# A 1x1 convolution on x tiles of 128 partitions, with the modes' width transform as a second pass

## The chip, the cores and the metric

The kernel runs on all 8 cores of one Trainium2 chip. Each core takes two of the sixteen images and works alone; nothing is exchanged. The metric is the device time of the slowest core, in microseconds. A core has TensorE (matrix multiply, an array of 128 x 128 cells that can be used as several smaller tiles at once), VectorE, ScalarE, POOL (GpSimd) and SP (SyncE, which here issues most of the DMAs). Matmuls read SBUF and write PSUM, which has 128 partitions of eight banks with 512 fp32 values each.

## The reference, cut to what matters

Two layers on x of shape (16, 64, 256, 256), fp32. The first is a Fourier layer, the second a Walsh-Hadamard layer.

```python
# layer 0
x_ft = jnp.fft.rfft2(x, axes=(-2, -1))
top = jnp.einsum('bixy,ioxy->boxy', x_ft[:, :, :16, :16], w1)
bot = jnp.einsum('bixy,ioxy->boxy', x_ft[:, :, H - 16:, :16], w2)
x_spec = jnp.fft.irfft2(out_ft, s=(H, W), axes=(-2, -1))   # out_ft: top and bot, else 0
x_loc = jnp.einsum('oi,bixy->boxy', conv_w, x) + conv_b[None, :, None, None]
h = jax.nn.gelu(x_spec + x_loc + x, approximate=False)
...                                                        # group norm over 32 groups
# layer 1
f = fwht(fwht(x, axis=-1), axis=-2)
f = jnp.einsum('oc,bchw->bohw', Wq, f)
f = jnp.sign(f) * jnp.maximum(jnp.abs(f) - T, 0.0)
return ifwht(ifwht(f, axis=-1), axis=-2) + x
```

The sum `x_spec + x_loc + x` is the convolution stage of the kernel: for each output row a product over 64 input channels (the weights with the identity added, so that `+ x` comes with it) and a product over 32 kept modes of that row (16 cosines, 16 sines) with a table along the width.

## The kernel before

**Stages.** `modes()` first reads both images and transforms them to the kept modes (16 loads of 2 MB, lines 188 to 315), loads the mode weights and multiplies by them (line 290). Then `images()` runs, for each of the two images: the convolution stage with gelu and the statistics, the group norm with a 128 x 128 product that mixes channels ("mix", line 715), and 32 steps (two channels each) of four Walsh-Hadamard products: fwd_w (line 730), fwd_h (737), inv_h (746), inv_w (755), with the threshold between them on ScalarE, VectorE and POOL. The steps of an image run as a pipeline, and its last ones already contain the first units of the next image's convolution.

**A convolution unit** is four rows of the upper and of the lower half image (`f`), 1024 values on each of 128 PSUM partitions, one slot of two banks; there are four slots and 32 units an image. Line 677 multiplies for each row and half 96 partitions of weights (64 of the channels, 32 of that row's modes, kept side by side in the upper half of the image's memory, so the 64 channels' weights stand there 256 times) with 96 partitions of x and of the width table. Each matmul writes 64 PSUM partitions, so the two halves use two column tiles of the array. x comes in loads of two rows and both halves, 256 KB, onto 64 partitions (line 566); eight buffers, three of which are shared with tiles of the steps (`gathered`, `sign`, `soft`). A load waits until the unit that read its buffer is out of TensorE.

**Rows units** (`modes_to_rows`, line 648) make the rows' modes out of the kept modes: 16 matmuls of 64 partitions into 32 columns, whose result ScalarE or VectorE copies (lines 574, 576) into the upper memory. There are four quarters with four such units each; the first quarter is made ahead, the others between conv units.

**What each handover copies.** VectorE and POOL write the convolution weights again for the second image (`copy_conv`, line 412), and VectorE writes the width table into the three shared buffers (`copy_basis`, line 879).

**Order of the work.** It is written out by hand: `schedule()` lists the units of all kinds in TensorE's order with the slot of each, and the other engines walk the same list. A semaphore per slot counts "full" (TensorE done) and another "copied" (the reader done). SP issues its DMAs in program order; behind the last y store of an image stand the loads of x from the ninth on.

## Time and profile before

| | us |
|---|---|
| median of 3 runs | 1039.44 (1031.95 to 1107.98) |
| profiled execution, span of the slowest core (core 5) | 1060.6 |
| the same execution, all cores | 1018.3 to 1060.6 |
| TensorE busy in it | 897.5 (85%) |
| ScalarE, VectorE, POOL busy | 659.9, 530.8, 324.5 |
| conv matmuls of image 0, of image 1 (core 5) | 248.78 to 329.41, 644.00 to 736.96 |

The profile shows no time of the execution outside the span. The page slices the span into 40 parts and gives busy shares in tenths; the DMA digit is the mean busy share of 16 DMA engines, PEclk the clock granted to TensorE in tenths of full speed (2.4 GHz). A row of a timeline gives the start, the time that the merged instructions take together, the engine, the line, the tiles, the count, and in brackets the idle time before with what ended it. An fp32 matmul stands as two instructions in the rows of the trace.

### The profile page before, as it was taken

The page shows a single profiled execution, that of the slowest core. Times are in us where ns is not written, and L with a number is a line of the kernel's source. Part 1 is how long each engine was busy: PE and PEld are TensorE (multiplying, and loading weights), DVE is VectorE, ACT ScalarE, POOL GpSimd, SP SyncE. Part 2 cuts the span into 40 slices and gives each one's busy share as a digit, 9 for nine tenths or more (in the row PEclk, how much of TensorE's full clock was granted, in tenths as well). Part 3 has the DMA queues.
Part 4 walks back from the last instruction along what each step waited for, and adds up shares of the span by engine and source line. Part 5 has one row for each costly group of instructions (what it writes and reads, how often), then busy time and mean ns, then how long its engine had stood idle before and what let it go on. Part 6 is the DMA issues. An engine that isn't in the chain of part 4 may idle for free.

```text
span 1060.6 us, 18762 instructions; the slowest of 8 cores (1018.3 to 1060.6 us)
## 1 busy us (share of the span) xinstructions
PE 897.5 (85%) x7876; PEld 745.0 (70%) x7876; DVE 530.8 (50%) x712; ACT 659.9 (62%) x697; POOL 324.5 (31%) x210
## 2 busy tenths in 40 slices
PE   2778841458996997999999998897998899999996
PEld 1333311446654996999999986563998799999996
DVE  0211121024544663666677775545464466677775
ACT  0112210124666964888999984564883788999993
POOL 0000101100000000665677776000000456677774
PEclk9989875878998887788999999999787688999999
DMA  7999999948995771244455565997664044455554
GB/s 215 298 273 271 271 197 208 211 100 177 200 204 142 316 253 46 80 140 140 150 161 164 160 180 161 200 201 138 280 257 139 20 139 140 141 160 160 160 160 154
DMA packets 88450, 190.09 MB, mean 179 GB/s; under 512 B 11792, under 2 KB 15408, under 8 KB 86320
## 3 DMA queue, kind: packets, MB, share of 16 engines
q1 hardware_dynamic: 78016, 170.88, 57.2%
q0 software_dynamic: 4224, 16.78, 7.9%
q10 hardware_dynamic: 6128, 1.25, 0.7%
q8 instruction: 63, 1.03, 0.4%
q14 instruction: 19, 0.16, 0.1%
HBM read 120.44 MB, written 68.44 MB: 178 GB/s over the span
## 4 chain that ended last, share of the span: by engine, by line
PE 63%; DMA 7%; DVE 3%; ACT 3%; issue 1%; SPq 0%; DVEq 0%
PE psum L730 13%; PE psum L715 12%; PE psum L755 12%; PE psum L746 11%; PE psum L677 6%; PE psum L737 6%; PE psum L648 3%; DMA gathered<-x 3%; DMA soft<-x 2%; DMA sign<-x 1%; ACT image L767 1%; ACT along_w L831 1%; DMA xin<-x 1%; ACT gathered L838 1%; DVE st L920 0%
## 5 line engine op out<-in xcount | busy, mean ns | idle before, releaser
L867 POOL TENSOR_TENSOR soft<-soft,sign 128x1024 f32<-128x1024 f32 x64 | 137.4, 2146 | 527.9 <-ACT soft L835 527.9
L551 POOL TENSOR_TENSOR freq<-soft 128x512 f32<-128x512 f32 x128 | 160.4, 1274 | 5.0
L755 PE MATMUL psum<-wht_full,along_h 128*128 128x128 f32 x1024 | 139.5, 294 | 10.2 <-DVE along_h L991 10.1
L715 PE MATMUL psum<-mix,image 128*128 128x128 f32 x1024 | 139.7, 311 | 5.4 <-ACT image L767 5.1
L730 PEld LDWEIGHTS psum<-wht_full,gathered 128*128 128x128 f32 x992 | 130.3, 209 | 18.7 <-issue 16.6
L715 PEld LDWEIGHTS psum<-mix,image 128*128 128x128 f32 x1024 | 139.1, 226 | 5.7 <-issue 5.2
L755 PEld LDWEIGHTS psum<-wht_full,along_h 128*128 128x128 f32 x1024 | 132.8, 206 | 11.6 <-issue 11.6
L730 PE MATMUL psum<-wht_full,gathered 128*128 128x128 f32 x992 | 136.6, 296 | 0.8 <-ACT gathered L838 0.7
L746 PE MATMUL psum<-wht_full,freq 128*128 128x128 f32 x1024 | 132.9, 286 | 0.0
L746 PEld LDWEIGHTS psum<-wht_full,freq 128*128 128x128 f32 x1024 | 127.1, 202 | 0.5 <-issue 0.4
L838 ACT ACTIVATE gathered<-image 128x1024 f32<-128x1024 f32 x62 | 126.3, 2037 | 0.0
L907 DVE BATCH_NORM_STATS2 resid<-image 128x6 f32<-128x512 f32 x128 | 82.0, 685 | 80.3 <-ACT image L777 75.8
L777 ACT ACTIVATE image<-psum,channel_cols 128x1024 f32<-128x1024 f32 (+1 forms) x66 | 71.7, 1089 | 79.9 <-PE psum L677 79.9
L954 DVE TENSOR_TENSOR soft<-psum,thr 128x1024 f32<-128x1024 f32 x64 | 78.4, 1225 | 60.1 <-ACT psum L827 60.1
L238 PE MATMUL psum<-image,fwd_h 128*64 128x512 f32 x256 | 71.3, 705 | 42.7 <-DMA image<-x 42.7
L677 PE MATMUL psum<-xin,image 128*64 128x256 f32 x640 | 84.7, 396 | 9.1 <-DMA xin<-x 6.0
L737 PE MATMUL psum<-along_w,wht 128*128 128x512 f32 x256 | 80.0, 438 | 10.5 <-DVE along_w L964 10.5
L990 DVE TENSOR_TENSOR along_h<-first_t,psum 128x512 f32<-128x512 f32 x64 | 44.0, 688 | 86.2 <-ACT first_t L856 86.2
L964 DVE TENSOR_TENSOR along_w<-psum,along_w 128x1024 fp32r<-128x1024 f32 x64 | 78.0, 1218 | 14.8 <-ACT along_w L831 14.6
L979 DVE SCALAR_TENSOR_TENSOR resid<-psum,resid 128x1024 f32<-128x1024 f32 x63 | 76.7, 1218 | 8.4 <-PE psum L755 6.6
L307 ACT ACTIVATE rows<-psum 128x512 f32<-128x512 f32 x32 | 19.1, 597 | 96.6 <-PE psum L238 96.6
L238 PEld LDWEIGHTS psum<-image,fwd_h 128*64 128x64 f32 x256 | 22.4, 158 | 80.3 <-issue 51.6
(75 smaller groups left out, 1062.9 us busy)
## 6 DMA issues: line engine op xcount, KB each, us to landing
image<-x SPq DMA_DIRECT2D x16, 2048.0 KB, 27.5
resid<-normed SPq DMA_DIRECT2D x126, 256.0 KB, 3.8
y<-resid SPq DMA_DIRECT2D x63, 512.0 KB, 2.9
normed<-image SPq DMA_DIRECT2D x12, 2048.0 KB, 6.8
xin<-x SPq DMA_DIRECT2D x80, 256.0 KB, 7.8
image<-w_re POOLq DMA_DIRECT2D x4, 2048.0 KB, 20.2
image<-w_im POOLq DMA_DIRECT2D x4, 2048.0 KB, 21.3
gathered<-x SPq DMA_DIRECT2D x16, 256.0 KB, 8.5
```

Of the source, the lines that this page charges most:

```text
L238: mm = pe.matmul(psum[NPP * j:NPP * j + NPP, 2 * n + u, :], fwd_h[:, s, :], xin[:, g % BUFS, c0:c0 + 2, W * s:W * s + W], start=(s == 0), ...
L551: engine.tensor_tensor(freq[:, i % 2, s], part[:, :, 0], part[:, :, 1], op).then_inc(freq_made, 1)
L677: mm = pe.matmul(psum[C * f:C * f + C, 2 * slot + r // 2, W * (r % 2):W * (r % 2) + W], upper[:, at:at + C], x_bufs[j % X_BUFS][:, f, row, :],
L715: mm = pe.matmul(psum[:, bank + q // 4, P * (q % 4):P * (q % 4) + P], image[:, at:at + P], k["mix"][:, :], start=True, stop=True)
L730: mm = pe.matmul(psum[:, bank + o, at:at + P], rows_of, k["wht_full"][:, :], start=True, stop=True)
L737: mm = pe.matmul(psum[:, bank + o, :], k["wht"][:, :], along_w[:, part, 512 * o:512 * o + 512], start=(part == 0), stop=(part == 1))
L746: mm = pe.matmul(psum[:, bank + o, H * t + P * s:H * t + P * s + P], freq[:, i % 2, s, o, P * t:P * t + P], k["wht_full"][:, :], start=Tru ...
L755: mm = pe.matmul(psum[:, bank + o, W * r + P * s:W * r + P * s + P], along_h[:, s, o, r::2], k["wht_full"][:, :], start=True, stop=True)
L838: act.activation(gathered.rearrange("p o m r -> p m o r"), mixed[:, :, 2 * step + 2:2 * step + 4, :], ACT.Copy).then_inc(step_gathered, 1)
L867: pool.tensor_tensor(part, part, sign[:, i % 2, :], ALU.mult).then_inc(soft_made, 1)
L907: op = dve.bn_stats(parts[:, 2 * i + q, :], image[:, at:at + 512])
L954: dve.tensor_tensor(put, over, k["thr"][:, :].unsqueeze(1).broadcast_to([P, 2, 2 * W]), ALU.subtract).then_inc(copied[SLOT_OF["fwd_h"]], 1)
```

## The change

x is also given in a second layout, `x_conv`, in which one unit of the convolution is 128 partitions with 4 KB each: the two row pairs of the unit on partitions 0 to 63 and 64 to 127 (`g`), both halves `f` side by side. A load is now one unit, 512 KB. The weights stand once, on both partition halves, and need not be copied again; the width table stands four times 32 partitions. Units are made in pairs. The first pass multiplies 64 channels (four 64 x 64 array tiles: `g` picks the rows, `f` the columns, 512 columns of x each, start of the accumulation). The second pass adds the modes' part for both units: 32 modes into 64 outputs, 256 columns, eight 32 x 64 tiles. Each of the four 32-partition groups of rows holds the modes for one of four PSUM banks, which is why `modes_to_rows` now writes 32 x 4 partitions, four units in all, ahead of the convolution. `copy_conv` and `copy_basis` are gone.

```diff
-    quarter = ROW_UNITS // QUARTERS
     for k in range(CONV_AHEAD, ROW_UNITS):
-        unit("conv", k, (CONV_AHEAD + len(units)) % SLOTS)
-        n = k % quarter - CONV_AHEAD
-        if k < ROW_UNITS - quarter and 0 <= n < SPEC_UNITS:
-            unit("rows", SPEC_UNITS * (k // quarter + 1) + n, (CONV_AHEAD + len(units)) % SLOTS)
+        unit("conv", k, k % SLOTS)
...
-            (STEPS + 1, "inv_w"): [("next_conv", 0, 0)], (STEPS + 1, "inv_h"): [("next_conv", 1, 1)]}
+            (STEPS + 1, "inv_h"): [("next_conv", 0, 0), ("next_conv", 1, 1)]}
...
-            q = X_ROWS * W
-            sp.dma_start(x_bufs[j % X_BUFS][0:C].rearrange("p f r w -> p f (r w)"),
-                         x_c[index, :, :, q * j:q * j + q]).then_inc(x_in[j % X_BUFS], 16)
+            sp.dma_start(x_bufs[j % X_BUFS].rearrange("p f q -> p (f q)"),
+                         x[index, j]).then_inc(x_in[j % X_BUFS], 16)
...
                 for o in range(ROWS_O):
-                    for h in range(2):
...
-                        mm = pe.matmul(put[:, :, :, o],
-                                       kept[half, :, :, :, ROWS_O * u + o].rearrange("p j r a -> p (j r a)"),
-                                       rows_h[:, quarter], start=True, stop=True)
+                    for q in range(BANKS):
+                        for h in range(2):
+                            half = slice(HALF * h, HALF * h + HALF)
+                            put = psum[NY * q:NY * q + NY, 2 * slot + h, :].rearrange("p (n o) -> p n o", o=ROWS_O)
+                            rows_q = k["inv_h"][half, :].rearrange("p (f u q e) -> p q u e f", f=2, q=BANKS, e=2)
+                            mm = pe.matmul(put[:, :, o],
+                                           kept[half, :, :, :, ROWS_O * i + o].rearrange("p j r a -> p (j r a)"),
+                                           rows_q[:, q], start=True, stop=True)
...
-                    for f in range(2):
-                        at = P * (ROWS * i + r) + C * f
-                        mm = pe.matmul(psum[C * f:C * f + C, 2 * slot + r // 2, W * (r % 2):W * (r % 2) + W],
-                                       upper[:, at:at + C], x_bufs[j % X_BUFS][:, f, row, :],
-                                       start=True, stop=True)
-                mm.then_inc(full[slot], 1)
+            def convolve(b, i):
+                slots = [count(b, "conv", i + n)[0] for n in range(PAIR)]
+                for n in range(PAIR):
+                    pe.wait_ge(*slot_free(b, "conv", i + n))
+                    pe.wait_ge(x_in[(i + n) % X_BUFS], 16 * (b * (ROW_UNITS // X_BUFS) + (i + n) // X_BUFS + 1))
+                    for g in range(2):
+                        half = slice(C * g, C * g + C)
+                        for f in range(2):
+                            pe.matmul(psum[C * f:C * f + C, 2 * slots[n] + g, :], k["conv"][half, :],
+                                      x_bufs[(i + n) % X_BUFS][half, f, :], start=True, stop=False)
+                if i == 0:
+                    for u in range(SPEC_UNITS):
+                        pe.wait_ge(*in_sbuf(b, "rows", u))
+                for row in range(2):
+                    for q in range(BANKS):
+                        group = slice(NY * q, NY * q + NY)
+                        for f in range(2):
+                            mm = pe.matmul(psum[C * f:C * f + C, 2 * slots[q // 2] + q % 2, W * row:W * row + W],
+                                           spec_rows[group, 4 * (i // PAIR) + 2 * row + f, :],
+                                           k["inv_w"][group, :], start=False, stop=row == 1)
+                        if row == 1 and q % 2 == 1:
+                            mm.then_inc(full[slots[q // 2]], 1)
...
-                    for n in range(VECTOR_COPIES, CONV_COPIES):
-                        copy_conv(pool, k, n).then_inc(conv_by_pool, 1)
...
-                        for n in range(SHARED):
-                            copy_basis(n)
```

The order of instructions, first at the start of image 0's convolution on TensorE. L648 (before) and L620 (after) are the rows units, L677 the conv units before, L635 and L645 the first and the second pass. Counts here are matmuls, of which the trace shows two instructions each. Before:

```order
L648 MATMUL psum<-inv_h,kept 32x2x32 x64
L677 MATMUL psum<-xin,image 64x256 x20
L677 MATMUL psum<-gathered,image 64x256 x4
L648 MATMUL psum<-inv_h,kept 32x2x32 x16
L677 MATMUL psum<-sign,image 64x256 x4
L677 MATMUL psum<-soft,image 64x256 x4
L648 MATMUL psum<-inv_h,kept 32x2x32 x16
```

and with the change:

```order
L620 MATMUL psum<-inv_h,kept 32x64 x256
L635 MATMUL psum<-xin,conv 64x512 x8
L645 MATMUL psum<-inv_w,image 64x256 x16
L635 MATMUL psum<-xin,conv 64x512 x8
L645 MATMUL psum<-inv_w,image 64x256 x16
```

All 256 matmuls of an image's rows now stand ahead of its first conv unit, and a pair of units is 8 + 16 matmuls where two units were 16.

Second, TensorE at the handover from image 0's steps to image 1, from the last fwd_h (L737, now L706) on; inv_h is L746 (now L715), inv_w L755 (now L724). Before:

```order
L737 MATMUL psum<-along_w,wht 128x512 x4
L648 MATMUL psum<-inv_h,kept 32x2x32 x16
L755 MATMUL psum<-wht_full,along_h 128x128 x8
L648 MATMUL psum<-inv_h,kept 32x2x32 x32
L746 MATMUL psum<-wht_full,freq 128x128 x8
L648 MATMUL psum<-inv_h,kept 32x2x32 x16
L755 MATMUL psum<-wht_full,along_h 128x128 x8
L677 MATMUL psum<-xin,image 64x256 x8
L746 MATMUL psum<-wht_full,freq 128x128 x8
L677 MATMUL psum<-xin,image 64x256 x8
L755 MATMUL psum<-wht_full,along_h 128x128 x8
```

and with the change:

```order
L706 MATMUL psum<-along_w,wht 128x512 x4
L620 MATMUL psum<-inv_h,kept 32x64 x64
L724 MATMUL psum<-wht_full,along_h 128x128 x8
L620 MATMUL psum<-inv_h,kept 32x64 x128
L715 MATMUL psum<-wht_full,freq 128x128 x8
L620 MATMUL psum<-inv_h,kept 32x64 x64
L724 MATMUL psum<-wht_full,along_h 128x128 x8
L715 MATMUL psum<-wht_full,freq 128x128 x8
L635 MATMUL psum<-xin,conv 64x512 x8
L645 MATMUL psum<-inv_w,image 64x256 x16
L724 MATMUL psum<-wht_full,along_h 128x128 x8
```

The rows units there hold four times as many matmuls, and both first conv units stand as one pair ahead of the last inv_w.

Third, VectorE at the same handover: L979 (now L933) adds the residual to inv_w's result, L990 and L991 (now L939 and L940) make `along_h` for inv_w. Before:

```order
L979 SCALAR_TENSOR_TENSOR resid<-psum,resid 128x1024
L990 TENSOR_TENSOR along_h<-first_t,psum 128x512
L991 TENSOR_TENSOR along_h<-first_t,psum 128x512
L412 COPY image<-conv 96x2048
L979 SCALAR_TENSOR_TENSOR resid<-psum,resid 128x1024
L879 COPY gathered<-xin 64x1024
L879 COPY sign<-xin 64x1024
L879 COPY soft<-xin 64x1024
L990 TENSOR_TENSOR along_h<-first_t,psum 128x512
L991 TENSOR_TENSOR along_h<-first_t,psum 128x512
L979 SCALAR_TENSOR_TENSOR resid<-psum,resid 128x1024
```

and with the change:

```order
L933 SCALAR_TENSOR_TENSOR resid<-psum,resid 128x1024
L939 TENSOR_TENSOR along_h<-first_t,psum 128x512
L940 TENSOR_TENSOR along_h<-first_t,psum 128x512
L933 SCALAR_TENSOR_TENSOR resid<-psum,resid 128x1024
L939 TENSOR_TENSOR along_h<-first_t,psum 128x512
L940 TENSOR_TENSOR along_h<-first_t,psum 128x512
L933 SCALAR_TENSOR_TENSOR resid<-psum,resid 128x1024
```

Nothing of VectorE stands between the last steps' own operations any more.

## Rows read from the trace of the kernel before

**Rows 1.** The page's head and its DMA digits, 40 slices of the span.
```profile
span 1060.6 us, 18762 instructions; the slowest of 8 cores (1018.3 to 1060.6 us)
...
DMA  7999999948995771244455565997664044455554
```

**Rows 2.** The page's chain of work that ended last, by engine.
```profile
PE 63%; DMA 7%; DVE 3%; ACT 3%; issue 1%; SPq 0%; DVEq 0%
```

**Rows 3.** Table by stretch: length, five engines' busy us, PEclk, DMA share, GB/s.
```profile
39.00:117.00 78.00, 62.23 (x277) 25.28 (x276) 9.32 (x40) 15.23 (x30) 0.00 (x0) 0.91 0.99 277
184.00:196.00 12.00, 8.64 (x296) 8.05 (x284) 0.00 (x0) 3.49 (x9) 2.58 (x2) 1.00 1.03 208
258.00:288.00 30.00, 29.50 (x416) 19.80 (x414) 14.28 (x23) 20.14 (x19) 0.00 (x0) 1.00 1.06 199
...
345.00:355.00 10.00, 9.73 (x73) 9.52 (x73) 7.58 (x12) 9.57 (x13) 0.00 (x0) 0.81 0.85 342
345.00:405.00 60.00, 59.73 (x448) 59.52 (x448) 38.54 (x60) 44.33 (x55) 0.00 (x0) 0.81 0.76 272
660.00:720.00 60.00, 55.62 (x713) 34.63 (x709) 30.51 (x48) 36.34 (x35) 0.00 (x0) 1.00 1.04 200
```

**Rows 4.** DMA issues by line: count, KB each, median us to landing.
```profile
xin<-x SPq DMA_DIRECT2D x80, 256.0 KB, 7.8
```

**Rows 5.** Timeline of TensorE, two pieces of image 0's convolution stage.
```profile
279.35 1.95 PE L677 MATMUL psum<-xin,image 128*64 128x256 f32 x16
281.22 1.15 PE L648 MATMUL psum<-inv_h,kept 64*32 64x64 f32 x32
282.30 1.95 PE L677 MATMUL psum<-xin,image 128*64 128x256 f32 x16
...
291.62 2.30 PE L677 MATMUL psum<-xin,image 128*64 128x256 f32 x16 [0.30 <-DMA xin<-x]
294.23 1.08 PE L677 MATMUL psum<-xin,image 128*64 128x256 f32 x8 [0.30 <-DMA xin<-x]
```

**Rows 6.** Timeline of TensorE in `modes()`: height and width transforms, then the mode product.
```profile
26.72 3.70 PE L238 MATMUL psum<-image,fwd_h 128*64 128x512 f32 x16 [1.53 <-DMA image<-x]
30.36 1.08 PE L264 MATMUL psum<-cols,fwd_w 128*32 128x264 f32 x4
...
210.27 3.86 PE L290 MATMUL psum<-image,kept_modes 128*6 128x64 f32 x127 [5.15 <-issue]
219.85 11.39 PE L290 MATMUL psum<-image,kept_modes 128*6 128x64 f32 x387 [5.72 <-issue]
```

**Rows 7.** Table by stretch: the first burst of L290 in rows 6.
```profile
210.30:214.10 3.80, 3.80 (x127) 3.55 (x128) 3.41 (x3) 1.56 (x4) 0.00 (x0) 0.50 1.03 214
```

**Rows 8.** Timeline of TensorE, start and end of image 0's convolution stage.
```profile
240.22 5.92 PE L648 MATMUL psum<-inv_h,kept 64*32 64x64 f32 x123 [8.97 <-DMA kept<-mixed_modes]
...
248.78 6.01 PE L677 MATMUL psum<-xin,image 128*64 128x256 f32 x40 [1.53 <-DVE image L574]
...
328.35 1.06 PE L677 MATMUL psum<-soft,image 128*64 128x256 f32 x8
```

**Rows 9.** Timeline of TensorE: the handover, and the end of image 1's convolution.
```profile
631.23 1.15 PE L648 MATMUL psum<-inv_h,kept 64*32 64x64 f32 x32
...
641.95 2.12 PE L755 MATMUL psum<-wht_full,along_h 128*128 128x128 f32 x16 [1.02 <-DVE along_h L991]
...
653.51 2.90 PE L755 MATMUL psum<-wht_full,along_h 128*128 128x128 f32 x16 [3.71 <-DVE along_h L991]
...
735.90 1.06 PE L677 MATMUL psum<-soft,image 128*64 128x256 f32 x8
```

**Rows 10.** Timeline of VectorE at the handover: the last basis copy.
```profile
649.68 2.37 DVE L879 COPY soft<-xin 64x1024 f32<-64x1024 f32 x1
```

**Rows 11.** Timeline of ScalarE and VectorE behind image 0's last conv unit.
```profile
329.45 1.26 ACT L777 ACTIVATE image<-psum,channel_cols 128x512 f32<-128x512 f32 x2 [1.11 <-PE psum L677]
330.17 1.28 DVE L907 BATCH_NORM_STATS2 resid<-image 128x6 f32<-128x512 f32 x2 [0.51 <-ACT image L777]
```

115 lines of the change are left out of this document (34 added, 81 removed).

## The prediction

> **What bounds the kernel now.** I read the page's head first: the slowest core spans 1060.6 us, and the DMA digits stand at 9 in the forward transform and again in the two convolution stages [rows 1]. The chain gives TensorE 63% and DMA 7% [rows 2], an average over stages with different limits, so next came the table by stage [rows 3]. In both convolution stages (258 to 288 and 660 to 720 us) the 16 DMA engines are busy all the time (share 1.04 to 1.06) and move only 199 to 200 GB/s, with TensorE at clock 1.00 (2.4 GHz). In the forward transform (39 to 117 us) they are as full, 0.99, yet move 277 GB/s. The mode weights, at 184 to 196 us, fill them too, at 208 GB/s. What sets the slow two apart from the fast one is the destination: x in the convolution and the weights land on 64 partitions, the images of the transform on 128. Rows of x are read in pieces of 2 KB by both x loads, so the size of a piece does not explain it. The timeline agrees: with a rows unit behind it a conv unit comes every 2.95 us (279.35 to 282.30), 1.87 of which are its own; with none behind it, it comes after 2.61 us (291.62 to 294.23), the rest being waits for x [rows 5]. So loads bound the stage: 32 units of 512 KB at 200 GB/s are 84 us; conv matmuls stretch from 248.78 to 329.41, 80.6 us, and the first eight loads lie before them [rows 8].
>
> **The change, part by part.**
>
> *Loads.* A load now fills 128 partitions with 524,288 B, one per unit. I take 277 GB/s, the full-DMA row with 128 partitions [rows 3]: 1.89 us a unit. Bounds: no gain, 200 GB/s or 2.6 us; and 342 GB/s or 1.53 us, the best ten microseconds of the mix stage, mostly stores, with DMA at 0.85. The eight buffers now hold eight units instead of four. By the Trainium skill (HBM Reference, Specifications) a core has some 358 GB/s, and the estimate by that figure would be 987 us, since TensorE would then set the ends; no row here shows a read at that rate.
>
> *Matmuls.* An fp32 matmul is two instructions. Alone on its tile, one of 264 columns takes 0.23 us (four in 1.08 with a mean of 0.39: 1.08 - 0.39 over three), 0.87 ns a column [rows 6]. The 16 of L238, on two column tiles, take 3.70 us, where 512 columns alone would be 16 x 0.446 = 7.1: two run at once. The 127 of L290, on four column tiles, take 3.86 us at clock 0.50 (1.2 GHz) [rows 6, 7]: 30 ns each where 64 columns alone would take 111, so 3.7 at once. The next 387 take 29.4 ns each at a higher mean clock: I read this as the least that an instruction with its weight load costs. The two row tiles of L648 overlap too: 32 instructions in 1.08 us (281.22 to 282.30) are 34 ns each, where one alone is 56 [rows 5]. So tiles of different rows and of different columns run at once; four and eight together I take from these parts.
>
> First pass, per pair of units: 16 instructions of 512 columns on four tiles, 16 x 0.446 / 4 = 1.78 us. Second pass: 32 of 256 columns on eight tiles, 32 x 0.223 / 8 = 0.89, by the floor of 29.4 ns 0.94. Two changes of tile size: the cycle of 2.95 us holds 16 x 0.1075 + 32 x 0.0294 = 2.66 of work (107.5 ns: half of 0.215 for 256 columns, as two run at once), so two changes cost 0.29. A pair: 3.0 us, 1.5 a unit, against 1.89 for its load. ScalarE needs 1.26 and VectorE 1.28 a unit [rows 11]. The loads stay the bound, by a small margin.
>
> *Modes to rows.* An image still has 512 such instructions: now all at its start, before 128 there and 384 between conv units. At 29.4 ns they take 15.1 us, from 240.22 to 255.3 (conv units started at 248.78 [rows 8]). Loads cover this: eight units, 4.2 MB, need 15.1 us, and even those that start only at 240.22 are in by 255.3.
>
> *Image 0.* Pair 0 ends at 255.3 + 3.0 + 0.5 (the last copy of rows lies mostly beside the first pass) = 258.8, when loads 8 and 9 may go. The 24 loads left take 45.4 us, the first issue and the last landing some 2.5 (my choice; 7.8 with eight queued is the row [rows 4]), the rest of the last pair 2.1: conv ends at 308.8 instead of 329.41. TensorE alone would end at 258.8 + 15 x 3.0 = 303.8.
>
> *The tail.* The two units of a pair come out together, so ScalarE and VectorE have one unit more behind the last matmul. That is 1.26 + 1.28 [rows 11], of which about 1 overlaps: 1.6 us. Image 0 saves 20.6 - 1.6 = 19.0.
>
> *The handover to image 1.* TensorE is free at 631.23 [rows 9]. Behind it now stand rows 0 (128 x 29.4 ns, 3.8 us), a transform of 16 instructions (2.1), rows 1 and 2 (7.6), a transform, rows 3 (3.8), two transforms, pair 0 (3.0) and the last transform L755: 631.23 + 15.2 + 10.5 + 3.0 = 659.9, where it ended at 656.41 before. The basis copies on VectorE, the last of them until 652.05 [rows 10], had held that L755 up by 3.7 us; they are gone, and the weight copies on VectorE and POOL too. I count this at nothing more, since the longer rows take the place. With L755's result copied (1.2) pair 1 has its slots and SP, which stores y first, reaches the next loads: 661.2. Eight units are in by then. (The five loads ahead of one load of the residual are now 2.6 MB, 9.5 us at 277 GB/s, where 1.3 MB at 200 took 6.6: up to 2.9 us in one step, left to the range.) 661.2 + 45.4 + 2.5 + 2.1 = 711.2 instead of 736.96: 25.8, less 1.6 of tail, 24.2. TensorE alone would end at 661.5 + 45 = 706.5.
>
> *Edits with one answer.* The copies of the forward stage's end and the constants lie beside DMA-bound work: nothing. Some 0.1 MB more of constants is 0.4 us.
>
> **The sum.** 19.0 + 24.2 = 43.2 us; on the profiled span of 1060.6, which is all of its time that the profile shows, 1017. The median of the runs shown, 1039.44, is 2.0% below that span. The cores of this one execution spread from 1018.3 to 1060.6 [rows 1], and the timed runs lie inside. What is saved is load time, so it carries over in microseconds: 1039.4 - 43.2 = **996 us**.
>
> **The rivals.**
>
> *Tiles in order* (ends slower). The two instructions of an fp32 matmul share a tile. If the second held back every tile behind it, two would run at once and never four: a pair is then 16 x 0.223 + 32 x 0.112 + 0.29 = 7.4 us. Image 0's conv ends at 255.3 + 16 x 7.4 = 374, image 1's at 665 + 15 x 7.4 = 776; with the tails that is 46 and 41 us later, 1126 us. It decides from about 4.5 us a pair on (255.3 + 16 x 4.5 = 327). Against it: L238 issues four instructions for one tile, then four for the other, which in order would allow 1.33 at once; the row gives 1.9, and L290 3.7. For it: no row has row and column tiles together. By the Trainium skill (TensorE: Matmul & The Clock Gate, Part 3) matmuls start and end strictly in program order; by that rule this rival would hold, and the rows of L238 and L290 speak against it. 7%.
>
> *Loads no faster* (because of the pitch in memory or the other cores, not the partitions): 24 x 2.6 = 62.4 us instead of 45.4, 17 us less saved in each image: 43.2 - 34 = 9, 1030 us. Against it: the weights, from another tensor with other strides but also onto 64 partitions, show 208 GB/s. 12%.
>
> *The clock of the mix.* The mix, dense for 60 us, was granted 0.81 [rows 3]. If the conv stage now is too, a pair is 2.19 + 1.16 + 0.29 = 3.64 us and TensorE bounds it: 258.8 + 54.6 = 313.4 and 661.5 + 54.6 = 716.1, 34 us saved, 1006 us. 14%. Changes of tile size at twice the price come out alike: 10%.
>
> *Loads above 277.* At 342 GB/s TensorE sets both ends, 303.8 and 706.5: 53 us saved, 987. This I count within the forecast, which has 57%.
>
> **How the numbers follow.** Forecast, clock and tile-size cases are faster (81%); loads that are no faster end within 2%, which is about what a measurement of this kernel can tell from no change; the order case is slower. I give 0.80, 0.12 and 0.08. The forecast's own range is 982 to 1008. The range for 8 in 10 leaves out the order case and the outer ends of the clock: 976 to 1032.
>
> **What would show it.** In the conv stages a DMA share near 1 at some 277 GB/s, a first pass of 1.8 us and a second of 0.9 to 1 per pair, and TensorE waiting for x; the first conv matmul at 255, the ends near 309 and 711. Wrong would be pairs of over 4 us without a wait (order), 200 GB/s at full DMA (loads), 0.81 in the stage (clock), or a stretch from 631 to 662 that is longer.

## The result, and the profile after

The changed kernel takes 1001.9 us (median of four runs, 999.06 to 1002.58), the kernel before on the same chip 1035.7: a ratio of 0.968 with a 95% interval of 0.965 to 0.971, or about 34 us (30 to 36). On another chip it was 1026.1 against 1059.8 us, 0.965 (0.955 to 0.976). The medians are over all runs and the ratios over the faster of the two states in which executions come, so the two need not agree to the last digit.

The page of the changed kernel, head, DMA digits, instruction queue, chain by engine and the loads of x (name, count, KB each, us to landing); they answer to [rows 1, 2, 4]:

```profile
span 999.5 us, 19653 instructions; the slowest of 8 cores (983.1 to 999.5 us)
...
DMA  8999999994486576055555557594763155555544
...
q8 instruction: 67, 1.10, 0.5%
...
PE 59%; ACT 6%; DMA 5%; issue 3%; DVE 3%; SPq 0%; ACTq 0%; DVEq 0%
...
xin<-x_conv SPq DMA_DIRECT2D x40, 512.0 KB, 8.8
```

The queue q8 carries instruction code. A load of twice the bytes lands 8.8 us after its issue, where it was 7.8. DMA's share of the chain fell from 7% to 5%, and "issue" rose from 1% to 3%. That second number, time in which an engine of the chain waited for nothing that the profile shows, is where part of the expected gain went. The spans themselves don't give the size of the change: 1060.6 less 999.5 is 61 us, since in that one execution of the kernel before six cores passed a stretch behind the convolution of image 0 at clock 0.81 [rows 3], the slowest one also behind that of image 1 (0.81 from 760 to 810 us). Such a stretch costs a core 15 to 19 us in either kernel, and in the execution after it no core had one.

The table by stretch (columns as in [rows 3]) of the changed kernel, core 0: the rows and the cold start of pair 0, then convolution of image 0 and of image 1:

```profile
249.00:276.00 27.00, 13.99 (x560) 9.43 (x560) 2.45 (x2) 3.33 (x3) 0.00 (x0) 0.50 0.45 144
276.00:300.00 24.00, 24.00 (x396) 8.98 (x392) 19.34 (x32) 17.19 (x17) 0.00 (x0) 1.00 0.89 285
...
660.00:675.00 15.00, 13.43 (x228) 4.73 (x224) 11.85 (x20) 8.93 (x9) 0.00 (x0) 1.00 0.99 323
```

Where DMA is full (0.99) it now moves 323 GB/s, against 199 to 200 in the same stage before. And TensorE is busy for all 24 us of the second row, with DMA at 0.89: it has become the bound of image 0's stage.

The timeline of TensorE in the changed kernel, core 0 (start, length, line, operation, count, idle before and what ended it); L620 are the rows, L635 the first pass, L645 the second:

```profile
248.95 2.06 PE L620 MATMUL psum<-inv_h,kept 64*32 64x64 f32 x123 [10.26 <-DMA kept<-mixed_modes]
256.75 2.12 PE L620 MATMUL psum<-inv_h,kept 64*32 64x64 f32 x128 [5.74 <-issue]
262.94 2.12 PE L620 MATMUL psum<-inv_h,kept 64*32 64x64 f32 x128 [4.08 <-issue]
266.95 2.13 PE L620 MATMUL psum<-inv_h,kept 64*32 64x64 f32 x128 [1.88 <-issue]
270.40 0.43 PE L620 MATMUL psum<-inv_h,kept 64*32 64x64 f32 x5 [1.32 <-issue]
270.76 3.69 PE L635 MATMUL psum<-xin,conv 64*64 64x512 f32 x16
274.38 1.89 PE L645 MATMUL psum<-inv_w,image 32*64 32x256 f32 x32
276.20 1.95 PE L635 MATMUL psum<-xin,conv 64*64 64x512 f32 x16
278.08 1.12 PE L645 MATMUL psum<-inv_w,image 32*64 32x256 f32 x32
279.13 1.09 PE L635 MATMUL psum<-xin,conv 64*64 64x512 f32 x8
...
606.18 1.65 PE L620 MATMUL psum<-inv_h,kept 64*32 64x64 f32 x105
611.88 0.68 PE L620 MATMUL psum<-inv_h,kept 64*32 64x64 f32 x23 [4.05 <-issue]
...
635.01 1.12 PE L645 MATMUL psum<-inv_w,image 32*64 32x256 f32 x32
639.23 2.12 PE L724 MATMUL psum<-wht_full,along_h 128*128 128x128 f32 x16 [3.10 <-DVE along_h L940]
```

Three things are to be read here. A warm pair starts every 2.93 us (276.20 to 279.13): four tiles, then eight, do run at once. The rows come in bursts of 128 instructions that take 2.12 us, 16.6 ns each and at granted clock 0.50 (1.2 GHz), but between the bursts TensorE stands for 1.3 to 5.7 us "<-issue"; from the first row to the last it is 21.9 us. And the last transform L724 waits 3.10 us for VectorE.

Put together by stage, from the same timelines of all eight cores (means, us). *Start*: last mode product to first row. *Rows*: first to last. *Conv 0*: last row to the end of image 0's convolution. *Pair 0*: first row of image 1 to the end of its pair 0 (before: of unit 1). *Image 1*: end of image 0's last width transform, 4.5 us ahead of that first row, to the end of image 1's convolution. Before, rows were spread over the stage, so rows and conv 0 are one number there.

| kernel | start | rows | conv 0 | rows + conv 0 | pair 0 | image 1 |
|---|---|---|---|---|---|---|
| before, two profiles | 8.8, 8.8 | | | 87.4, 86.3 | 18.9, 18.6 | 109.1, 108.6 |
| changed, two profiles | 9.7, 9.7 | 21.5, 20.5 | 49.9, 49.3 | 71.4, 69.9 | 27.9, 27.1 | 85.7, 83.8 |
| halves of the partitions | 9.0 | 23.3 | 63.5 | 86.8 | 29.1 | 100.6 |
| halves of the columns | 9.4 | 20.4 | 50.9 | 71.3 | 27.4 | 85.6 |
| late loads, image 0 | 9.1 | 16.3 | 53.2 | 69.5 | 27.1 | 85.0 |
| half the rows' instructions | 9.8 | 13.4 | 49.2 | 62.6 | 18.4 | 76.7 |
| ScalarE's order | 9.5 | 21.1 | 49.1 | 70.2 | 27.4 | 81.5 |
| spread loads, image 1 | 9.2 | 21.7 | 49.6 | 71.3 | 22.0 | 80.0 |
| three edits | 15.7 | 16.5 | 49.0 | 65.6 | 22.4 | 76.5 |
| two edits | 9.6 | 20.7 | 49.1 | 69.7 | 21.4 | 75.5 |
| three edits, loads earlier | 9.7 | 17.5 | 49.1 | 66.7 | 21.3 | 75.6 |

By the means of the two profiles of each kernel the change saves 16.2 us in image 0 and 24.1 in image 1. The mix starts 9.1 us behind the last convolution matmul instead of 7.5, which costs 1.6 twice, and the start costs 0.9. That leaves 16.2 + 24.1 - 3.2 - 0.9 = 36.2 us, and 34.7 where the forward stage ends 1.5 us later, as in the second pair of profiles. Measured were 34 us on either chip by the medians, and 37 on the second by its ratio. The spans of the cores that passed both images without the clock of 0.81 agree: four of them take 1018.0 us on average in the second profile of the kernel before and four 984.0 in that of the changed one, 34.0 less.

### The profile page after: what moved, and what is told of

Its sections match the earlier page's. It is cut to its first block, busy times and chain, and to the rows that moved or that the text cites. A ratio compares the mean times of both kernels' runs of the same rounds, so it can differ in the third digit from the quotient of the medians.

```text
span 999.5 us, 19653 instructions; the slowest of 8 cores (983.1 to 999.5 us)
## 1 busy us (share of the span) xinstructions
PE 814.7 (82%) x8388; PEld 649.9 (65%) x8388; DVE 501.2 (50%) x690; ACT 623.5 (62%) x673; POOL 311.3 (31%) x204
## 4 chain that ended last, share of the span: by engine, by line
PE 59%; ACT 6%; DMA 5%; issue 3%; DVE 3%; SPq 0%; ACTq 0%; DVEq 0%
PE psum L699 14%; PE psum L724 13%; PE psum L715 11%; PE psum L706 6%; PE psum L684 6%; PE psum L635 5%; PE psum L645 3%; ACT image L736 3%; DMA normed<-image 2%; PE psum L620 2%; DMA gathered<-x_conv 1%; DMA xin<-x_conv 1%; ACT image L784 1%; ACT along_w L800 1%; ACT gathered L807 1%
## 5 line engine op out<-in xcount | busy, mean ns | idle before, releaser
L724 PE MATMUL psum<-wht_full,along_h 128*128 128x128 f32 x1024 | 136.5, 288 | 8.7 <-DVE along_h L940 8.7
L699 PEld LDWEIGHTS psum<-wht_full,gathered 128*128 128x128 f32 x992 | 120.5, 198 | 24.6 <-issue 24.3
L724 PEld LDWEIGHTS psum<-wht_full,along_h 128*128 128x128 f32 x1024 | 129.2, 201 | 10.1 <-issue 10.1
L699 PE MATMUL psum<-wht_full,gathered 128*128 128x128 f32 x992 | 129.7, 286 | 1.1 <-ACT gathered L807 1.0
L715 PE MATMUL psum<-wht_full,freq 128*128 128x128 f32 x1024 | 127.1, 278 | 0.0
L684 PE MATMUL psum<-mix,image 128*128 128x128 f32 x1024 | 119.6, 280 | 7.2 <-ACT image L736 5.1
L684 PEld LDWEIGHTS psum<-mix,image 128*128 128x128 f32 x1024 | 118.3, 197 | 8.3 <-issue 5.2
L715 PEld LDWEIGHTS psum<-wht_full,freq 128*128 128x128 f32 x1024 | 121.5, 195 | 0.2
L912 DVE TENSOR_TENSOR soft<-psum,thr 128x1024 f32<-128x1024 f32 x64 | 78.4, 1225 | 49.2 <-ACT psum L796 49.2
L746 ACT ACTIVATE image<-psum,channel_cols 128x1024 f32<-128x1024 f32 (+1 forms) x66 | 68.2, 1084 | 46.1 <-PE psum L645 46.1
L939 DVE TENSOR_TENSOR along_h<-first_t,psum 128x512 f32<-128x512 f32 x64 | 44.0, 688 | 97.0 <-ACT first_t L825 97.0
L865 DVE BATCH_NORM_STATS2 resid<-image 128x6 f32<-128x512 f32 x128 | 78.7, 682 | 25.1 <-ACT image L746 21.9
L706 PE MATMUL psum<-along_w,wht 128*128 128x512 f32 x256 | 77.4, 426 | 11.0 <-DVE along_w L918 11.0
L933 DVE SCALAR_TENSOR_TENSOR resid<-psum,resid 128x1024 f32<-128x1024 f32 x63 | 76.6, 1216 | 15.1 <-PE psum L724 15.1
L346 DVE COPY cols<-psum 128x132 f32<-128x132 f32 x64 | 15.0, 290 | 133.7 <-PE psum L248 133.7
L804 ACT ACTIVATE soft<-soft 128x1024 f32<-128x1024 f32 x64 | 67.6, 1057 | 22.9 <-DVE soft L912 22.9
## 6 DMA issues: line engine op xcount, KB each, us to landing
image<-x SPq DMA_DIRECT2D x16, 2048.0 KB, 27.9
```

Source lines behind the costliest of these rows:

```text
L684: mm = pe.matmul(psum[:, bank + q // 4, P * (q % 4):P * (q % 4) + P], image[:, at:at + P], k["mix"][:, :], start=True, stop=True)
L699: mm = pe.matmul(psum[:, bank + o, at:at + P], rows_of, k["wht_full"][:, :], start=True, stop=True)
L706: mm = pe.matmul(psum[:, bank + o, :], k["wht"][:, :], along_w[:, part, 512 * o:512 * o + 512], start=(part == 0), stop=(part == 1))
L715: mm = pe.matmul(psum[:, bank + o, H * t + P * s:H * t + P * s + P], freq[:, i % 2, s, o, P * t:P * t + P], k["wht_full"][:, :], start=Tru ...
L724: mm = pe.matmul(psum[:, bank + o, W * r + P * s:W * r + P * s + P], along_h[:, s, o, r::2], k["wht_full"][:, :], start=True, stop=True)
L865: op = dve.bn_stats(parts[:, 2 * i + q, :], image[:, at:at + 512])
```

## The experiments

**The kernel before and the changed one again, on another chip.** Both without an edit, beside the kernels that follow.

> The kernel before, unchanged, for a second profile. The forward stage (which the change does not touch in its code) ended at about 240 us before and 247 us after, averaged over the cores. If that is a difference between executions, this profile should vary by several us as well, anywhere from 239 to 248 us; if the change itself makes it (a further input of 8 MB and another placement in memory), it should stay within 1 us of 240. In the mix of the second image the granted clock was 0.81 on six cores of the first profile: if that is a property of the kernel, it shows again; if of the execution, it may not.

> The changed kernel, unchanged, on the same chip as the other three: 1000 to 1004 us, and in its profile the forward stage's end at 247 us if the change itself slows that stage, or somewhere between 239 and 248 us if executions merely differ. Rows of image 0: about 22 us from the first to the last matmul.

Measured: on this chip both kernels take some 24 us longer than on the first, so the differences of these runs can be compared and not the absolute times that were expected here and for the next two kernels (the 1000 to 1004 us were 1026.1). The last mode product of the kernel before ended at 230.3 us (mean of the cores; 230.6 in the first profile), the changed kernel's at 231.8 (237.4). So of the 7 us that the first profile of the changed kernel lost ahead of the rows, 1.5 are left here, and the other kernels with the change end there between 229.6 and 231.9, one excepted (238.2, two edits, on a third chip) and one whose loads were moved there. The stages proper repeat to 1.5 us in image 0 and 1.9 in image 1.

Most of the 7 us are lost ahead of the mode products, in the forward transform, whose code the change leaves as it was: in the two profiles with the late end its loads (39 to 117 us, mean of the cores) moved 266 and 267 GB/s, in the twelve others 278 to 281, and its last width transform ended at 151.6 and 155.1 us instead of 143.7 to 147.1. Ten of those twelve are of kernels with the change, so the change alone does not make it; why these loads were slower stays open. The clock of 0.81 belongs to the execution too: behind the convolutions of images 0 and 1 it was on six and four cores in the first profile of the kernel before, on two and four in this one. (The further input is 64 loads of 512 KB a core, 33.6 MB, and not 8 MB.)

**Each load in halves of the partitions.**

```diff
-            sp.dma_start(x_bufs[j % X_BUFS].rearrange("p f q -> p (f q)"),
-                         x[index, j]).then_inc(x_in[j % X_BUFS], 16)
+            to = x_bufs[j % X_BUFS].rearrange("p f q -> p (f q)")
+            for g in range(2):
+                half = slice(C * g, C * g + C)
+                sp.dma_start(to[half], x[index, j, half]).then_inc(x_in[j % X_BUFS], 16)
...
```

TensorE waits for both transfers of a load.

> Each load of x in two transfers of 256 KB, one for the lower and one for the upper 64 partitions, from the same contiguous memory. If the number of partitions that a transfer fills sets its rate (200 GB/s on 64 against 316 to 336 GB/s on 128 in the stage as changed), the stage falls back to 200 to 210 GB/s where only one half is in flight at a time and stays at 316 or above where both halves are in flight together: 1002 us (same) if the queues mix the halves, 1030 to 1040 us if they run one after the other. If the layout in memory or the pieces' length made the loads faster, nothing changes: 1000 to 1004 us and 316 to 336 GB/s.

Measured: 1057.3 us, where the kernel before takes 1059.8: almost nothing is left of the gain. By the table, image 0 takes 86.8 us as in the kernel before, and image 1 keeps 8 of its 24 us. Image 0's convolution stage takes 63.5 us instead of 49 to 50. The table by stretch of this kernel, core 2, both convolution stages, and then image 1 of core 0:

```profile
275.00:290.00 15.00, 12.38 (x192) 3.99 (x184) 9.94 (x17) 8.64 (x10) 0.00 (x0) 1.00 1.04 235
...
680.00:695.00 15.00, 11.00 (x176) 3.57 (x160) 7.42 (x12) 7.10 (x7) 0.00 (x0) 1.00 1.04 233
```

```profile
680.00:695.00 15.00, 14.73 (x200) 5.16 (x200) 9.87 (x17) 7.97 (x8) 0.00 (x0) 0.81 1.04 313
```

On core 2 DMA is full again (1.04) and moves 233 to 235 GB/s, with the same bytes from the same contiguous memory in pieces of the same 4 KB, and it is much the same in fifteen of the sixteen stages (eight cores, two images; 225 to 250 in slices of 5 us), between the 200 to 210 and the 316 that were expected.

The sixteenth is the last row: the same transfers, 313 GB/s, and image 1 in 93.7 us where the other cores take 99.7 to 103.7. There a half lands every 0.6 to 0.9 us, lower and upper in turn; in the other stage of that core two halves land at once, the upper one of a load and the lower one of the next, every 2.2 us. The clock of 0.81 is not the reason, as core 1 had it in image 1 as well, at 228 to 238 GB/s. Why they do so in that one stage stays open.

The timeline of TensorE on core 2 shows it waiting for x (L637 is the first pass here): the pass stands in two pieces, with a wait of 1.1 us ahead of the second unit:

```profile
288.85 1.09 PE L637 MATMUL psum<-xin,conv 64*64 64x512 f32 x8
291.07 1.09 PE L637 MATMUL psum<-xin,conv 64*64 64x512 f32 x8 [1.13 <-DMA xin<-x_conv]
```

By the Trainium skill (SBUF — State Buffer, "Can I just issue two DMAs to hit both halves?") two transfers at once, one to each half of the partitions, gain only 6% over one. Here two gain some 17% over the 199 to 203 GB/s of the kernel before (whose pieces were 2 KB), more than the page has, and in all stages but one stay far below one transfer over all partitions.

**Each load in halves of the columns**, as a control: two transfers again, pieces of 2 KB, but all 128 partitions each.

```diff
-            sp.dma_start(x_bufs[j % X_BUFS].rearrange("p f q -> p (f q)"),
-                         x[index, j]).then_inc(x_in[j % X_BUFS], 16)
+            to = x_bufs[j % X_BUFS].rearrange("p f q -> p (f q)")
+            for g in range(2):
+                part = slice(UNIT // 2 * g, UNIT // 2 * g + UNIT // 2)
+                sp.dma_start(to[:, part], x[index, j, :, part]).then_inc(x_in[j % X_BUFS], 16)
...
```

> Control for the split by partitions: each load of x again in two transfers of 256 KB, but each of them onto all 128 partitions (the first and the second half of the columns, in pieces of 2 KB instead of 4 KB). If the partitions that a transfer fills set its rate, the conv stages stay where the changed kernel has them: from the last rows matmul to the end of the conv stage 49 to 51 us for image 0 (63.5 with halves of the partitions), over 310 GB/s at full DMA share, and the whole kernel within 3 us of the changed kernel. If the number of transfers or the length of a piece did it, they fall back to about 63 us and some 240 GB/s, and the kernel to about the time before.

Measured: image 0's convolution stage takes 50.9 us, image 1 85.6, within 1.8 us of the changed kernel. Core 2 of this kernel by stretch:

```profile
275.00:290.00 15.00, 13.98 (x220) 5.05 (x224) 11.48 (x20) 10.45 (x10) 0.00 (x0) 1.00 0.98 304
290.00:305.00 15.00, 14.68 (x240) 5.09 (x227) 11.94 (x20) 10.18 (x11) 0.00 (x0) 1.00 1.02 344
```

So neither the number of transfers nor the length of a piece made the loads faster. What the two kernels differ in is the partitions that a transfer fills, and that costs the rate in all stages but the one of core 0; how the DMA engines come to it, no run shows. The whole kernel's time (1030.6 us, 1008.9 to 1070.9, against 1053.9 before) is too wide to add to that.

**Late loads for image 0.** Only two loads go ahead of the rows.

```diff
             for j in range(X_BUFS):
+                if j == PAIR:
+                    sp.wait_ge(*in_psum(0, "rows", SPEC_UNITS - 1))
                 load_x(sp, 0, j)
```

> For the first image the loads of units 2 to 7 of x are issued only when the last rows unit has come out of TensorE, so that nothing but the instruction code is transferred while the rows run. Theory: the rows' 512 matmuls (21.8 us, of which the matmuls themselves are four bursts of 2.1 us) wait for their code, 16 KB per 128 matmuls, and the code waits behind the loads of x: the gaps of 5.7 and 4.1 us become 1 to 2 us and the phase 13 to 16 us. Rival: the gaps have another cause (a cost of the instructions themselves, or semaphores), and the phase stays at 21 to 22 us. The time of the whole kernel gains little either way, since the loads that are put off (six of 1.6 us) have to be waited for later: 996 to 1006 us.

Measured: the rows take 16.3 us instead of 20.5, and TensorE's timeline (core 0, rows now at L622) shows that only the gaps changed:

```profile
239.19 2.06 PE L622 MATMUL psum<-inv_h,kept 64*32 64x64 f32 x123 [9.29 <-DMA kept<-mixed_modes]
243.70 2.14 PE L622 MATMUL psum<-inv_h,kept 64*32 64x64 f32 x128 [2.45 <-issue]
247.70 2.12 PE L622 MATMUL psum<-inv_h,kept 64*32 64x64 f32 x128 [1.86 <-issue]
251.43 2.12 PE L622 MATMUL psum<-inv_h,kept 64*32 64x64 f32 x128 [1.60 <-issue]
```

The DMA answer for this stretch (239 to 256 us) has four transfers of instruction code (the row below: queue, packets, MB, share) beside 0.52 MB of all else; the changed kernel's (249 to 271) has as many beside 3.80 MB:

```profile
q8 instruction: 4, 0.07, 1.5%
```

Four blocks, 0.07 MB: some 16 KB for each 128 matmul instructions with their weight loads. The packets themselves tie the gaps to the blocks: on core 0 of the changed kernel the four blocks finish at 255.2, 261.7, 265.5 and 269.2 us, and a burst starts 1.2 to 1.5 us behind each (256.75, 262.94, 266.95, 270.40); in this kernel it is 1.3 to 1.5 us. With x in flight the gap is 4 to 6 us, without it 1.6 to 2.5. By the Trainium skill (Runtime: NRT & Kernel Launch, Instruction fetch mechanics) code is refilled in blocks of 16 KiB, and crossing a block's end is mostly hidden. The size agrees; here it was not hidden. The likely reason is that a block of 128 such instructions lasts only 2.1 us: without x in flight the bursts come every 3.7 to 4.5 us, and mode products of 3.8 us a block ran 387 in a row without a gap [rows 6]. The stage as a whole gained nothing (69.5 against 69.9): what the rows gave, the loads that now came later took (conv 0 53.2). 1021.3 against 1026.1 us, with both ranges overlapping.

**Half the rows' instructions**, each writing two channels' places. The kernel leaves out the modes of half the channels.

```diff
-                for o in range(ROWS_O):
+                for o in range(ROWS_O // 2):
...
-                            put = psum[NY * q:NY * q + NY, 2 * slot + h, :].rearrange("p (n o) -> p n o", o=ROWS_O)
+                            put = psum[NY * q:NY * q + NY, 2 * slot + h, :].rearrange("p (n o) -> p o n", o=ROWS_O)
...
-                            mm = pe.matmul(put[:, :, o],
+                            mm = pe.matmul(put[:, 2 * o:2 * o + 2],
...
-                                           rows_q[:, q], start=True, stop=True)
+                                           rows_q.broadcast_to([HALF, 2, n]), start=True, stop=True)
```

> The rows' transform with half the instructions: each matmul writes the result of one output channel into the places of two (half of the channels' modes are left out of the computation), so that 256 instructions of 128 columns stand where 512 of 64 stood; the columns computed stay the same. If the instructions' code (16 KB for 128 of them) sets the phase, image 0's rows take 10 to 13 us instead of 20.5 to 21.5, and the handover to image 1 is 7 to 10 us shorter. If the price of an instruction (29 ns, as predicted) or of its columns sets it, 512 x 29.4 = 15.1 us become 7.5 to 15.1, a saving of at most 7.5 us beside the gaps: 14 to 21 us for image 0.

Measured: rows 13.4 us (7 to 8 less), pair 0 of image 1 18.4 (9 less), and the kernel 1008.7 us, a ratio to the kernel before of 0.948 (0.937 to 0.959). Its timeline of TensorE, core 0:

```profile
245.39 3.69 PE L621 MATMUL psum<-inv_h,kept 64*32 64x128 f32 x123 [10.54 <-DMA kept<-mixed_modes]
252.63 3.69 PE L621 MATMUL psum<-inv_h,kept 64*32 64x128 f32 x128 [3.56 <-issue]
258.83 0.64 PE L621 MATMUL psum<-inv_h,kept 64*32 64x128 f32 x5 [2.50 <-issue]
```

Twice the columns cost nearly twice the time (28.8 ns each), so the matmuls themselves are worth 8.0 us here and 8.9 there. What went is two of the four gaps, and of 13.0 us of waiting 6.1 are left. The columns don't explain that, as they stayed the same. A price of each instruction would halve too, but the waits stand between blocks of 128 and not in them, and with late loads for image 0 they fell while the instructions stayed: they belong to the code.

**ScalarE's order.** `first_t(31)` goes ahead of the GELU of image 1's unit 0.

```diff
-                        if step == STEPS + 1:
-                            gelu(b + 1, 0)
                     if 2 <= step <= STEPS + 1:
...
                         act.activation(first_t[:, :, :], halves_of("inv_h")[:, :, 0], ACT.Copy).then_inc(first_t_made, 1)
+                    if b + 1 < batch and step == STEPS + 1:
+                        gelu(b + 1, 0)
```

> ScalarE copies the last result of the layer (first_t) ahead of the first GELU of the next image, instead of behind it. Theory: the last inverse transform of image 0 waited 3.1 us for VectorE's along_h, which waited for that copy, which stood behind a GELU that now has to wait for the whole pair of conv units; with the order turned, the wait goes, the loads of x behind the last store start 3 us earlier, and the conv stage of image 1 ends 2 to 4 us earlier against the moment at which TensorE is free. Rival: the loads or the matmuls set that end anyway, and the stage's end moves by less than 1 us. Whole kernel: 2 to 4 us less, or nothing.

Measured: image 1 takes 81.5 us instead of 83.8 to 85.7. In its timeline of TensorE, core 4, the last L724 follows pair 0 without a wait:

```profile
615.05 1.12 PE L645 MATMUL psum<-inv_w,image 32*64 32x256 f32 x32
616.10 2.15 PE L724 MATMUL psum<-wht_full,along_h 128*128 128x128 f32 x16
```

In the changed kernel (ScalarE, core 0) a GELU, L746, stands in front of that copy, L825, and it waits for conv unit 0, whose result now comes out only with its pair:

```profile
636.17 1.11 ACT L746 ACTIVATE image<-psum,channel_cols 128x1024 f32<-128x1024 f32 x1 [4.68 <-PE psum L645]
637.18 0.59 ACT L825 ACTIVATE first_t<-psum 128x512 f32<-128x512 f32 x1
```

Whole kernel: 1026.4 us, a ratio of 0.963 (0.934 to 0.992), too wide to show 2 us.

**Spread loads for image 1.**

```diff
-                    if b + 1 < batch and s == STEPS - 4:
-
-                        for j in range(X_BUFS - SHARED):
-                            load_x(sp, b + 1, j)
+                    if b + 1 < batch and s % 4 == 0 and 0 <= s // 4 - 1 < X_BUFS - SHARED:
+                        load_x(sp, b + 1, s // 4 - 1)
```

> For the second image the first five loads of x are issued one at a time at steps 4, 8, 12, 16 and 20 of the layer of the first image, into the same buffers, which are free by then; the three others stay where they were. Theory: the rows of image 1 wait in the handover for their code behind these loads (gaps of 4.1 and 3.4 us); with nothing else in flight the gaps become 1 to 2 us, and TensorE is through with pair 0 in 24 to 27 us instead of 30.0 after it is free. Rival: the gaps belong to the rows themselves and stay; then nothing changes, or the layer's steps with a further load become slower by 1 us each. Whole kernel: 3 to 6 us less, or the same.

Measured: from the first row to the end of pair 0 22.0 us instead of 27.1 to 27.9, two less than the least expected; image 1 80.0. The 30.0 of the expectation is core 0 of the first profile (606.18 to 636.1). Whole kernel 1019.4 us, 0.957 (0.936 to 0.978). All cores passed the layer at clock 0.81 in this profile, so whether the spread loads slow its steps is read from the two edits below: there the cores without that clock take 280.1 to 282.2 us from the end of image 0's convolution to its last width transform, as in the changed kernel.

**Three edits**: the two last ones, and the first five loads of image 0 issued behind the third of four groups of stores of the mixed modes.

```diff
+                if n == NX // STORED - 2:
+                    for j in range(X_BUFS - SHARED):
+                        sp.dma_start(t["xin"][:, j].rearrange("p f q -> p (f q)"),
+                                     a["x_conv"][0, j]).then_inc(t["x_in"][j], 16)
...
```

> Three edits together: ScalarE's order (first_t ahead of the GELU), the five loads of x for image 1 spread over the layer, and the first five loads of x for image 0 issued while TensorE works on the last mode products, where the DMA engines moved only 30 to 54 GB/s, instead of beside the rows. If code waits behind loads of x: rows of image 0 in 15 to 18 us instead of 20.5 to 21.5, and the whole kernel 9 to 14 us below the changed kernel. If only ScalarE's order matters: 2 to 4 us below it. If the early loads hold up the code of the last mode products or the stores of the mixed modes: no gain or a loss in image 0.

Measured: 1016.1 us against 1058.1 for the kernel before. The rows take 16.5 us, but they start 6 us later (15.7 behind the last mode product). The first line of L622 in TensorE's timeline, core 0, says why:

```profile
247.69 2.06 PE L622 MATMUL psum<-inv_h,kept 64*32 64x64 f32 x123 [19.44 <-DMA kept<-mixed_modes]
```

The last stores and the load of the kept modes now travel among the loads of x, and the rows wait for them. From the last mode product to the end of image 0's stage it is 81.3 us, against 79.5 to 81.1: nothing won. The handover wins what both its edits promised.

**Three edits, with those loads earlier**, as soon as the last mode weights have landed (the edit against the three edits above).

```diff
-                if n == NX // STORED - 2:
+                if n == NX // STORED - 3:
+                    sp.wait_ge(w_in[2 * chunks - 1], 16)
```

> As the kernel with the three edits, but the five first loads of x for image 0 are issued some 8 us earlier, as soon as the last mode weights have landed, and not behind the last stores but one of the mixed modes. With the loads behind the stores the rows began 15.7 us after the last mode product, 6 us later than in the changed kernel, and took 16.5 us instead of 20.5 to 21.5, no gain from one to the other end. If the loads had held up the stores and the load of the kept modes, which they no longer meet: rows 9 to 10.5 us after the last mode product and 16 to 17 us long, conv end of image 0 4 to 5 us earlier than in the changed kernel, counted from the last mode product (79.5 to 81.1 us there). If they now hold up the code or the weights of the last mode products, these end 2 to 5 us later and nothing is won.

Measured: 1014.0 us against 1053.9. Start 9.7 and rows 17.5, close to the 16 to 17 of the first theory, but the last mode product now ends at 235.5 us, some 4.5 later than in its neighbours, and from there to the end of image 0's stage it is only 3 us shorter (76.4): no gain, as the rival had it. The mode products run in bursts of 128 too, with gaps "<-issue" of 5.7 to 6.0 us (core 2), so they are likely to wait for their code as the rows do.

**Two edits: ScalarE's order and the spread loads.** In the first run beside the last two, in the second alone, with more runs.

> Two edits together, ScalarE's order (first_t ahead of the GELU) and the five loads of x for image 1 spread over the layer; the start of image 0 as in the changed kernel. If the two gains are separate waits they add: from TensorE being free to the end of the conv stage of image 1 76 to 78 us, against 83.8 to 85.7 in the changed kernel, 81.5 and 80.0 with one of the edits alone; whole kernel 6 to 9 us below the changed kernel, 1.5 to 4 of them against either edit. If one wait hides behind the other: 79 to 80 us.

> The kernel with ScalarE's order and the spread loads once more, for its time against the kernel before. By the stages (from TensorE being free to the end of the conv stage of image 1: 75.5 us, against 83.8 to 85.7 in the changed kernel) it should be 8 to 10 us below the changed kernel, that is 42 to 46 us below the kernel before, a ratio of 0.955 to 0.961. If the shorter handover is given back later (by the mix or the layer of image 1), 0.965 to 0.970.

Measured: image 1 75.5 us (76.4 in the second), 7 to 10 below the two profiles of the changed kernel, at or just below the 76 to 78 expected, so the two waits add. 1013.3 us beside 1053.9 on one chip, and on another, where the kernel before is at 1036.0, 992.5 us: a ratio of 0.956 (0.953 to 0.958), below the 0.968 (0.965 to 0.971) of the change as it stands. This version beats the kernel before directly, and the changed kernel by these two ratios, which stand on different chips; the changed kernel itself was not run on this one.

## Why the prediction came out as it did

The forecast was 996 us and 43 us saved; 1001.9 and 34 were measured. Step by step:

- **The loads.** That 64 partitions hold the rate at 200 GB/s and 128 lift it was right, and the two split kernels show it. The size was too low: 277 GB/s, the row of the forward transform, was taken, and the stage moves 304 to 344 in most stretches where DMA is full. The row at 342 [rows 3], mostly stores, came nearer, the case "loads above 277". By the Trainium skill (HBM Reference, Specifications) a core has some 358 GB/s; stretches of 10 to 15 us at full DMA share here lie between 293 and 392, on both sides of it. The bound therefore changed hands: 16 pairs of 2.93 us are 46.9 of the 49.3 to 49.9 us of image 0's stage, and in image 1 TensorE (core 0 of the first profile) waits for x three times, for 3.05 us together. A load at 304 to 344 GB/s still takes 1.5 to 1.7 us against the 1.47 of its unit, but eight lie ready when the stage begins, so that in image 0 only some of the last pairs are held up (one every 3.1 to 3.2 us). "The loads stay the bound, by a small margin" was wrong by a small margin.
- **The pairs.** 3.0 us was forecast, 1.78 + 0.94 + 0.29; it is 2.93, 1.88 from the first pass's start to the second's and 1.05 back. The order case (*tiles in order*) would have made it 7.4; nothing of it is seen.
- **The rows.** This step failed. 512 x 29.4 ns gave 15.1 us; it is 20.5 to 21.5, made of other parts: 8.9 us of matmuls and 11 to 13 of waiting for code, which was no term of the sum. The 29.4 ns were the mode product on four column tiles, taken for the least that an instruction costs; on eight tiles it is 16.6. And the gaps of 5.15 and 5.72 us "<-issue" around bursts of 127 matmuls stood in [rows 6], and were left out of the price. "Loads cover this" overlooked that the loads are what makes the gaps long. The clock was 0.50 until 276, so pair 0 took 5.4 us instead of 3.0.
- **Image 0.** 20.6 us were to be saved ahead of the tail and 16.2 were: the rows cost 5.4 to 6.4 us more, and the pairs behind them gave 4 back. The rest, some 2 us, is the comparison: the forecast started from core 5, whose stage took 89.2 us, and the cores' mean is 86.3 to 87.4.
- **The tail.** 1.6 us forecast, 9.1 less 7.5 measured.
- **The handover.** 25.8 us were to be saved and 24.1 were, by errors that cancel. From the first row to the end of the last L724 it is 33 to 34 us and not 28.7. On core 0 of the first profile (35.2) one sees gaps for code of 4.05 and 3.43 us, transforms at granted clocks of 0.50 and 0.56 (3.8 and 3.4 us instead of 2.1), and 3.10 us for ScalarE's order, against rows of 8.5 us instead of 15.2. ScalarE's order was no term of the sum at all: I named the work behind L755, and not what stands ahead of `first_t` on ScalarE. The stage behind it then was 4 to 5 us shorter than forecast, by faster loads and pairs.
- **The clock.** 0.81 in the convolution, a rival, did not come in the changed kernel's two profiles: behind pair 0 both stages are at 1.00. In the split kernel (halves of the partitions) two cores had it in image 1's stage, so it can come.
- **What was counted at nothing.** The start costs 0.9 us. The forward stage ended 1.5 or 7 us later, the 7 us with slower loads ahead of the mode products, for a reason that is left open.
- **The sum.** It was taken off the median of three runs, and one of them, 1108 us, lay outside the cores' spread and not inside it, as written. Of the saving 9.4 us are missing; the steps above give 4.4 in image 0, 1.7 in image 1, 0.9 at the start and 1.5 in the forward stage. That the total came within 6 us is in part luck: the kernel before came out at 1035.7 us instead of 1039.4 once a fourth run was in, and what the rows cost was in large part given back by loads and pairs faster than forecast.

## What to carry to other kernels

Before any rate is put on a load, ask how many partitions it fills, and take the rate from the row that is like the stage to come, its peak included. A step that issues hundreds of short instructions is priced by its code: look for gaps "<-issue" at round counts, and keep large transfers away from it. When a result comes out later in a larger group, follow each in-order queue that waits for it, and ask what stands behind that wait.

## What the runs showed of the hardware

- With eight tiles in turn, matmul instructions of 64 columns with their weight loads take 16.6 ns each on average at a granted clock of 0.50, and those of 128 columns 28.8.
- Code arrives in blocks of some 16 KB, one for 128 matmul instructions with their weight loads; TensorE stood 1.3 to 2.5 us for one with little else in flight and 4.1 to 5.7 behind loads of x.
- Transfers to 64 partitions each, both halves in flight, reach 233 to 239 GB/s together on core 2 and much the same in fifteen of sixteen stages (313 in the sixteenth); transfers to 128 partitions mostly reach 304 to 344.
- The clock of 0.81 that the forecast feared comes and goes with the execution, in kernels with and without the change. In one profile of the changed kernel core 0 passed the mix of image 0 at 0.99 and core 3 at 0.81 (table by stretch, a line from each core):

```profile
330.00:380.00 50.00, 47.90 (x415) 47.74 (x413) 35.26 (x56) 36.28 (x47) 0.00 (x0) 0.99 0.77 279
```

```profile
330.00:380.00 50.00, 50.00 (x378) 50.00 (x377) 31.94 (x50) 42.09 (x50) 0.00 (x0) 0.81 0.70 283
```

From the end of image 0's convolution to its last width transform the cores of all kernels take either some 280 us or some 299. What brings it on was not tried.
